# A graph network's attention stages on one core: TensorE takes a tile's products with the counts in a group ahead of the wait for the mask

**Profile.** The page is one execution under the profiler, slowest core; times in us unless marked ns, Lnnn a source line. Parts: engine busy times, 40 slices in busy tenths (PEclk is TensorE's granted clock), DMA queues, the critical chain, the costliest instruction groups (busy, mean ns, idle before and its releaser), DMA issues. The chain is left out here.

```text
span 2126.6 us, 63582 instructions
## 1 busy us (share of the span) xinstructions
PE 1734.2 (82%) x21987; PEld 1347.7 (63%) x21987; DVE 1582.6 (74%) x3455; ACT 1379.3 (65%) x2350; POOL 305.1 (14%) x451
## 2 busy tenths in 40 slices
PE   4999984598998738899892699998989985488884
PEld 1333333588898628889882466665548984488883
DVE  7998987899999888999998522222332247899996
ACT  0256885999999659999995622221213355799986
POOL 2465511557400030000000000000000000100000
PEclk9999997799999878999996899999999998699997
DMA  2000000010101000011001200000001010000002
GB/s 85 4 1 2 3 2 27 14 40 27 40 31 36 2 26 29 27 40 39 27 27 50 96 1 0 0 0 7 1 13 43 20 61 14 8 21 28 21 22 99
DMA packets 34799, 54.96 MB, mean 26 GB/s; under 512 B 10668, under 2 KB 26240, under 8 KB 34432
## 3 DMA queue, kind: packets, MB, share of 16 engines
q1 hardware_dynamic: 31232, 51.64, 7.2%
q0 software_dynamic: 3328, 0.06, 0.1%
HBM read 43.19 MB, written 8.49 MB: 24 GB/s over the span
## 5 line engine op out<-in xcount | busy, mean ns | idle before, releaser
L1201 PE MATMUL ps<-R,M 128*128 128x132 f16 (+1 forms) x8640 | 826.8, 221 | 190.5 <-DVE M L1120 112.3
L1201 PEld LDWEIGHTS ps<-R,M 128*128 128x128 f16 x8640 | 762.8, 97 | 219.7 <-issue 115.3
L1075 ACT ACTIVATE Rm<-rows,cB 128x1280 bf16<-128x1280 f32 (+3 forms) x816 | 846.9, 1131 | 32.1 <-DVE Mn L1110 18.8
L1209 PE MATMUL ps<-HB,C 128*128 128x66 f16 x6400 | 590.0, 193 | 0.0
L1209 PEld LDWEIGHTS ps<-HB,C 128*128 128x128 f16 x6400 | 571.4, 97 | 0.0
L1120 DVE TENSOR_TENSOR M<-Rm,C 128x1280 f16<-128x1280 bf16 (+3 forms) x816 | 532.5, 678 | 37.1 <-ACT Rm L1075 29.7
L1540 PE MATMUL psA<-R,C 128*128 128x512 f16 (+1 forms) x1200 | 254.1, 351 | 22.1 <-POOL ones L1574 9.5
L600 PE MATMUL acc<-ohc,ohl 128*128 128x420 f16 (+1 forms) x1161 | 246.1, 348 | 26.5 <-DVE ohl L564 23.9
L562 DVE TENSOR_SCALAR ohc<-cells,near 128x1280 f16<-128x1280 f16 x387 | 215.0, 556 | 28.3 <-PE acc L600 24.2
L1123 DVE SCALAR_TENSOR_TENSOR M<-rows,cN,C 128x1280 f16<-128x1280 f32 (+1 forms) x144 | 217.7, 1512 | 0.0
L600 PEld LDWEIGHTS acc<-ohc,ohl 128*128 128x128 f16 x1161 | 89.4, 97 | 175.3 <-DVE ohl L564 120.9
(11 more groups left out here) (294 smaller groups left out, 2318.2 us busy)
## 6 DMA issues: line engine op xcount, KB each, us to landing
rows<-rowd SPq DMA_DIRECT2D x32, 640.0 KB, 3.8
rows<-rowd SPq DMA_DIRECT2D x16, 320.0 KB, 3.4
xd<-R SPq DMA_DIRECT2D x4, 640.0 KB, 2.9
xr<-xd SPq DMA_DIRECT2D x20, 128.0 KB, 2.1
xd<-HB SPq DMA_DIRECT2D x1, 2560.0 KB, 8.1
xr<-xd SPq DMA_DIRECT2D x5, 512.0 KB, 5.4
R<-in_x SPq DMA_DIRECT2D x1, 2432.0 KB
xr<-in_x SPq DMA_DIRECT2D x19, 128.0 KB, 2.0
```

The source lines that it names most:

```text
L1075: a.activation(Rm[:, s % SG, 0:wide(p)], rows[:, p % 2, 0:wide(p)], ACT.Relu, bias=cB[:, ds(h + s * nh, 1)]).then_inc(s_R, 1)
L1201: m = pe.matmul(region(p % 2, r), lhsT, rhs, start=first, stop=True, skip_group_check=True)
L1209: m = pe.matmul(both[:, :, cw:2 * cw], C[:, s * NP + p * W + r * P:][:, 0:P], VP[:, s, :, ds(h * cw, cw)], start=False, stop=True, skip_gr ...
```

**Old kernel.**

- median of 3 runs: 2128.43 us (2127.01 to 2130.7)
- the profiled execution: time: 2128.39 us
- the profiled execution: span: 2126.6 us
- busy, PE / DVE / ACT: 82% / 74% / 65% of the span
- mask products, L1201, M: 8640, 826.8 us busy; idle before them 190.5 us
- counts products, L1209: 6400, 590.0 us busy
- counts products of the last block, L1204: 640, 119.8 us busy
- ScalarE's comparisons, L1075: 816, 846.9 us busy, mean 1131 ns
- VectorE's masks, L1120: 816, 532.5 us busy, mean 678 ns
- VectorE's one-operation masks, L1123: 144, 217.7 us busy, mean 1512 ns

**Reference program.**

```python
# first block, two layers; H = 8 heads, D = 32
h = (x @ W).reshape(N, H, D)
e = leaky_relu(el[src] + er[dst], 0.2)
ex = exp(e - segment_max(e, dst)[dst])
alpha = ex / segment_sum(ex, dst)[dst]
out = segment_sum(alpha[:, :, None] * h[src], dst)
...
# last block, 4 heads 64 wide
e = exp(-leaky_relu(alpha_src[src] + alpha_dst[dst], 0.2))
hp = segment_sum(e[:, None] * h[dst], src) / segment_sum(e, src)
```

**Patch.** Before, TensorE waited for the mask of a source tile and then took, for each block in turn, the product with the mask and the product with the counts. Now it takes all products of this source tile with the counts, then waits for the mask, and then takes the ten products with the mask. The number and the sizes of the products are the same. In the first block the flag that starts a fresh sum moves to the counts' products of source tile 0. The signal that the tile is finished now comes with the last mask product. In the last block only the five products with VS of 8 source tiles in 20 move.

```diff
                                 for s in range(NT):
+                                    Cd = lambda d: C[:, s * NP + p * W + d * P:][:, 0:P]
+                                    opens = s == 0
+                                    sides = lambda r: (r % 2, r // 2) if split else (0, r)
+                                    for r in range(RG):
+                                        side, d = sides(r)
+                                        if split and side and s in TURNED:
+                                            pe.matmul(region(p % 2, r), Cd(d), VS[:, TURNED.index(s), :, ds(h * cw, cw)],
+                                                      start=False, stop=True, skip_group_check=True)
+                                        if not split:
+                                            both = region(p % 2, r).rearrange("p (l c) -> p l c", l=2)
+                                            pe.matmul(both[:, :, cw:2 * cw], Cd(d), VP[:, s, :, ds(h * cw, cw)],
+                                                      start=opens and r % 3 == 0, stop=True, skip_group_check=True)
                                     cut(pe, q, s, lambda eng, sem, value: eng.wait_ge(sem, value))
                                     for r in range(RG):
-                                        first = s == 0 and r % 3 == 0
-                                        side, d = (r % 2, r // 2) if split else (0, r)
+                                        side, d = sides(r)
                                         lhsT = (Mn if side and s in TWO else M)[:, s % SG, d * P:(d + 1) * P]
                                         rhs = UV[:, s, :, ds(h * (2 * cw) + side * cw, XW)]
-                                        m = pe.matmul(region(p % 2, r), lhsT, rhs, start=first, stop=True,
+                                        m = pe.matmul(region(p % 2, r), lhsT, rhs, start=split and opens and r % 3 == 0, stop=True,
                                                       skip_group_check=True)
-                                        if split and side and s in TURNED:
-                                            m = pe.matmul(region(p % 2, r), C[:, s * NP + p * W + d * P:][:, 0:P],
-                                                          VS[:, TURNED.index(s), :, ds(h * cw, cw)], start=False, stop=True,
-                                                          skip_group_check=True)
-                                        if not split:
-                                            both = region(p % 2, r).rearrange("p (l c) -> p l c", l=2)
-                                            m = pe.matmul(both[:, :, cw:2 * cw], C[:, s * NP + p * W + r * P:][:, 0:P],
-                                                          VP[:, s, :, ds(h * cw, cw)], start=False, stop=True,
-                                                          skip_group_check=True)
                                     m.then_inc(s_P, 1)
```

**Estimate beforehand.** The prediction took the masks (VectorE, ScalarE), not TensorE, to bound the attentions. With 0.6 us off the first block's two attention ends and 0 to 0.3 us off the last block, 2128.4 - 0.7 = 2127.7 us, range 2122 to 2134.

**Outcome.** New time over old: 0.9973, so close to no change.

The changed kernel takes 2122.15 us (median of 10 runs, 2120.35 to 2124.18); the kernel before, run beside it, 2127.49 us (10 runs). The ratio is 0.9973, 95% interval 0.9964 to 0.9982: 5.3 us faster. The profiled execution has a span of 2120.2 us against 2126.6 us.

A forecast was written before the change was run, and what follows sets the result against it.

The forecast's parts named there:

- TensorE's cost per tile: First block's attention: a mask product and a counts product take 0.09 us a pair, about 0.9 us a source tile, before and after.
- The way to a slower kernel: Ten 66-column products in a row take 0.045 us each; VectorE waits about 5 us per layer; 2138 us; chance of slower 0.11.
- The ends of the stages: End of each first-block attention: the 1.33 us gap from last mask to sums shrinks by about 0.3 us, twice, 0.6 us.
- It reaches the end only where nothing else runs: Mid-stage, 0.3 us of counts products moved into TensorE's wait brings no mask sooner; gain only at an attention's end.
- Busy 149.47 of 150 us: VectorE's busy time in a window of the first block's attention, taken to show that masks, not TensorE, set the pace.
- a gain beyond 0.2%: Would need masks to wait for TensorE often, which the full VectorE speaks against; chance of faster 0.12.
- 331 us / 320 tiles = 1.03 us: The stage's pace per source tile in the first block, set against TensorE's cost of about 0.9 us.

**Why the prediction missed.**

The prediction was 2127.7 us, no change, and 2122.15 us was measured, 5.3 us faster than before (interval of the ratio 0.9964 to 0.9982). That is inside the range of 2122 to 2134 us by 0.15 us, which is luck: nothing in the sum led there. The main cause is one that the sum doesn't have: in the first block each head's destinations are worked in two parts, and at the turn from part 0 to part 1 ScalarE, with no slack, waited 0.24 us for TensorE's last products. The change took this wait away at 14 such turns, which gives 4.7 of the 5.3 us. Point by point:

- **TensorE's cost per tile: right.** (The products with the mask and those with the counts, ten of each per source tile.) It was said that a mask product and a counts product take 0.09 us together in any order, about 0.9 us a tile. After the change ten counts products in a row take 0.31 us and ten mask products 0.57 us. The way to a slower kernel, that narrow products in a row would take 0.045 us each, did not come true: 0.031 us each.
- **The ends of the stages: right.** 0.3 us was given for each of the two attentions of the first block, where nothing runs behind the last mask but its products; the gap from the last mask to the taking of the sums shrank from 1.33 to 1.05 us, 0.28 us each.
- **"It reaches the end only where nothing else runs": wrong, and this is the step that failed.** The step said that work moved ahead of a mask is worth something only at the very end of an attention. There is a second kind of place where TensorE's last product is waited for by an engine with no slack: the turn from part 0 to part 1 of each head (a part is a half of the destinations). Part 0 is wide (1280 columns) and takes 21.9 us, before and after; there ScalarE waits 0.7 us a head for VectorE. Part 1 is 1220 columns wide and ScalarE paces it: between two evictions (its takings of a part's sums out of PSUM) it runs 15 comparisons in 18.31 us with no gap. At this turn ScalarE stood 0.24 us for TensorE's last twenty products behind part 0's last mask. With ten of them done ahead of the mask, the wait is gone and the eviction even begins 0.06 us before the comparison ahead has ended, so part 1 takes 18.65 instead of 18.96 us. Seven heads of each attention have 0.31 us, the first one 0.15 us: 2.3 us of the 2.4 us that each attention lost.
- **The link to the masks.** In part 1 of the kernel before, VectorE began the masks of tiles 4, 6, 10, 14 and 18 0.12 us after ScalarE's comparison had ended, the least distance in the trace: it was waiting for ScalarE. After the change it is 0.32, 0.28 and 0.19 us for tiles 4, 6 and 10, and still 0.12 us for tiles 14 and 18: ScalarE still sets the pace at the end of part 1. VectorE's waits were too short to be seen in busy time: two of its operations in a row overlap by 0.08 us (a mask of 0.79 us is followed by the next after 0.70 us), so a mask that starts 0.08 us late leaves no idle time. "Busy 149.47 of 150 us" was read as VectorE setting every step of the stage, which it didn't, and as speaking against a gain beyond 0.2%; 0.27% came. The pace of "331 us / 320 tiles = 1.03 us" hid the same thing: 331 us is not the length of a stage (the two windows read for it, 150 and 181 us, add up to it). A stage is 326.0 us or 1.02 us a tile, and this is the mean of 21.9 / 20 = 1.09 us in part 0 and 18.96 / 20 = 0.95 us in part 1.
- **The row was there.** The waits of the kernel before list, for the first attention, ScalarE's eviction waiting for TensorE 5.4 us in 8 waits with a longest of 3.6 us. The longest is the stage's end, which the prediction used. The other seven, about 0.25 us each, are the turns; the prediction has no term for them.

The main cause was shown from both sides. Six more kernels carried asserted bounds that cost 8.9 us ahead of the attention; with these bounds alone the kernel took 2137.2 us, and the attentions were as long as before, 326.0 us each. Held against that: with the eviction moved one comparison later and TensorE's work as before the kernel took 2133.7 us; with the counts products ahead on tiles 11 to 19 of part 0 alone, 2133.5 us and stages as short as with the full change; with them ahead on every tile but the last of each part, 2137.3 us; with them in a row but behind the wait, 2137.1 us. With the last tile of part 0 (tile 19) alone it was 2136.0 us, because TensorE comes to this tile with a backlog: its lead has to be gained out of idle time at earlier tiles, 0.57 us at tile 11, and only 0.12 us at tile 19. Whether the last block's 0.45 us come from the change isn't settled: its attention took 260.1 to 261.2 us over the seven kernels that leave this block as it was and 259.6 us after the change, and no run changed this block alone.

**What to carry to other kernels.**

When a stage is made of parts of different widths, find the pacing engine of each part, not of the stage. Then go through the waits that come once per part: one of 0.25 us that fell on the engine with no gap, 14 times over, was worth 4.7 us here, while counts products moved into TensorE's 50 us of waits for masks (both attentions together) on every tile but the last of a part were worth nothing. In a list of waits, take the longest out, divide the rest by its count, and look in the timeline whether they come once per turn of the loop. Work moved ahead of a wait helps only as far as the engine has idle time ahead of that wait to do it in.

**What the runs showed of the hardware that was not expected.**

- VectorE's mask operations had two sets of durations with no effect on the pace. In the last block, which is the same in all six experiments, the 640-column mask took a mean of 487 ns in four of them and 483 ns in the two that have the counts products ahead of the wait on nine or more tiles of a part of the first block; in the first block the mean was 806 ns with the products in a row behind the wait and 801 ns with all tiles but the last ahead, in stages of 326.0 us both. The cause is open. A mean that shifts by 1% is no evidence of a faster engine; the distance between starts is.
- Ten 128 x 128 weights, each with only 66 columns behind it, go at 0.31 / 10 = 0.031 us a product. The Trainium skill, page "TensorE: Matmul & The Clock Gate", section "Wait — 56ns, not 53.3ns?", gives the distance of two starts at the upper clock as the columns over 2.4 GHz plus about 2.5 ns; worked out from it, an estimate of 30.0 ns for 66 columns and 57.5 ns for 132. The trace agrees, with 0.31 and 0.57 us for ten, at a granted clock of 1.00 (2.4 GHz).
- ScalarE's comparisons of 1220 columns follow each other after (14.5 - 1.3) / 11 = 1.20 us (twelve in a row are busy 14.5 us together), where one alone takes 1.30 us. The Trainium skill, page "ScalarE: Activation LUTs", section "What ACT_TABLE_LOAD costs", gives 280 ns + 0.833 ns a column for an operation with a bias per partition and an overlap of about 93 ns between two in a row; worked out from it, an estimate of 1.203 us a step for 1220 columns. The trace agrees within 1%.
- Asserted bounds on a table value that three engines load 40 times each cost 2137.18 - 2128.28 = 8.9 us; in the trace the first mask starts 402.60 - 391.86 = 10.7 us later, and the attentions are as long as before.
